# An expert kernel that moves the shared block to the front of its second half, and the gate transposes one block later

**Profile.** How to read it: one execution, slowest core, us unless ns; L and a number is a source line. 1 busy time by engine, 2 the same in 40 slices (tenths; PEclk the granted TensorE clock), 3 DMA queues, 4 the chain that set the end, 5 groups by cost and what they waited for, 6 DMA issues and landing times.

```text
span 154.1 us, 4542 instructions; the slowest of 8 cores (153.2 to 154.1 us)
## 1 busy us (share of the span) xinstructions
PE 143.6 (93%) x1762; PEld 112.4 (73%) x1762; DVE 117.7 (76%) x318; ACT 97.0 (63%) x242; POOL 63.9 (41%) x88
## 2 busy tenths in 40 slices
PE   5999999999999999999998999899999979999970
PEld 5866465767567877877765767678989769999960
DVE  2868898788975977685899779708997997687663
ACT  3438699787677877775899899706359443334410
POOL 6298489899999994598011000020110000010001
PEclk9999999999999999999999999999999999999999
DMA  3010124005589107400000000000000000001001
GB/s 101 5 27 32 55 83 92 11 0 163 136 180 244 38 21 182 94 4 0 2 4 0 0 4 2 4 4 0 0 4 0 2 2 4 0 0 38 0 0 34
DMA packets 7039, 6.07 MB, mean 39 GB/s; under 512 B 739, under 2 KB 6378, under 8 KB 7018
## 3 DMA queue, kind: packets, MB, share of 16 engines
q1 hardware_dynamic: 6640, 5.64, 14.6%
q10 hardware_dynamic: 378, 0.14, 0.4%
HBM read 5.01 MB, written 0.77 MB: 38 GB/s over the span
## 4 chain that ended last, share of the span: by engine, by line
PE 56%; issue 15%; ACT 12%; DVE 12%; POOL 3%; POOLq 1%; DVEq 0%; ACTq 0%
PE T L1080 10%; PE O L1241 8%; ACT probs L991 8%; PE S L1214 6%; PE S L1205 5%; DVE neg_max L726 4%; PE T L1318 3%; PE T L1096 3%; PE S L1288 2%; POOL qp L510 2%; PE S L1290 2%; PE S L1289 2%; PE Y L1173 1%; DVE probsT L733 1%; PE Y L1089 1%
## 5 line engine op out<-in xcount | busy, mean ns | idle before, releaser
L726 DVE TENSOR_REDUCE neg_max<-S 128x1 f32<-128x512 f32 x64 | 41.0, 684 | 12.4 <-PE S L1214 11.9
L991 ACT ACTIVATE probs<-S,neg_max 128x512 f32<-128x512 f32 x64 | 43.4, 690 | 2.8 <-DVE neg_max L726 2.7
L1080 PE MATMUL T<-ident,probs 128*128 128x128 f32 x256 | 33.7, 273 | 0.9 <-ACT probsT L999 0.6
L1080 PEld LDWEIGHTS T<-ident,probs 128*128 128x128 f32 x256 | 28.6, 141 | 2.2 <-issue 0.9
L999 ACT ACTIVATE probsT<-T 128x512 f32<-128x512 f32 x35 | 20.8, 600 | 14.0 <-PE T L1080 13.8
L481 POOL TENSOR_TENSOR stats<-stats,mhalf 128x2 f32<-128x2 f32 (+1 forms) x7 | 5.2, 746 | 57.2 <-DVE stats L615 57.2
L1038 ACT ACTIVATE act<-S,late_cols 128x256 f32<-128x256 f32 x30 | 14.2, 474 | 18.8 <-PE S L1290 18.8
L1205 PE MATMUL S<-k_stack,qc 96*32 96x512 f16 (+11 forms) x320 | 20.1, 340 | 0.9 <-ACT k_stack L982 0.4
L733 DVE COPY probsT<-T 128x512 f32<-128x512 f32 x29 | 19.7, 680 | 1.0 <-PE T L1080 1.0
L1214 PE MATMUL S<-toep,qp 128*128 128x264 f16 (+23 forms) x128 | 18.5, 267 | 0.0
L843 DVE SCALAR_TENSOR_TENSOR h_sb<-S,late_cols,act 128x256 f32<-128x256 f32 x30 | 14.5, 484 | 5.2 <-PE O L1318 3.8
(11 more groups left out here) (209 smaller groups left out, 219.9 us busy)
## 6 DMA issues: line engine op xcount, KB each, us to landing
toep<-embedding_lines_dram SPq DMA_DIRECT2D x2, 192.0 KB
k_stack<-splits_dram SPq DMA_DIRECT2D x3, 128.0 KB, 2.7
q_stack<-splits_dram SPq DMA_DIRECT2D x3, 96.0 KB, 2.4
x_in<-in_L_attn_x SPq DMA_DIRECT2D x1, 256.0 KB, 2.9
splits_dram<-h_sb SPq DMA_DIRECT2D x1, 256.0 KB, 2.0
out_dram<-xn SPq DMA_DIRECT2D x2, 128.0 KB, 1.8
splits_dram<-act SPq DMA_DIRECT2D x1, 192.0 KB, 2.6
w<-in_L_ffn_sw SPq DMA_DIRECT2D x2, 64.0 KB, 2.2
```

The lines of the kernel that those rows point to most:

```text
L726: V.tensor_reduce(neg_max[:, t:t + 1], S[t % NS][:, :], AX, ALU.max, negate=True).then_inc(s_m, 1)
L991: A.activation(probs[:, t % NE, :], S[t % NS][:, :], ACT.Exp, bias=neg_max[:, t:t + 1], accum_out=sums[:, t:t + 1]).then_inc(s_e, 1)
L1080: last = pe.transpose(bank[:, t * P:(t + 1) * P], src[:, t, :], ident[:, :])
```

**Old kernel.**

| what | before |
|---|---|
| time, median of 3 runs (lowest to highest) | 155.97 us (155.93 to 156.13) |
| the profiled execution's own time | 155.88 us |
| its span, slowest core (all cores) | 154.1 us (153.2 to 154.1) |
| TensorE (PE) busy | 143.6 us, 93% |
| VectorE (DVE) busy | 117.7 us, 76% |
| ScalarE (ACT) busy | 97.0 us, 63% |
| TensorE idle from 124 to 126 us | 0.78 us |

**Task.**

```python
def _L0_ffn_ref(x, gw, gb, w1, b1, w3, b3, w2, b2, sw1, sb1, sw3, sb3, sw2, sb2):
    xf = x.reshape(-1, DIM)                      # 128 features
    weights, indices = _gate(xf, gw, gb)         # top 4 of 32 experts, from the best 4 of 8 groups
    cw = jnp.zeros((T, E), xf.dtype).at[jnp.arange(T)[:, None], indices].add(weights)
    def body(y, p):
        w1e, b1e, w3e, b3e, w2e, b2e, we = p
        h = jax.nn.silu(xf @ w1e + b1e) * (xf @ w3e + b3e)     # 64 hidden
        return (y + we[:, None] * (h @ w2e + b2e), None)
    y, _ = jax.lax.scan(body, y0, (w1, b1, w3, b3, w2, b2, cw.T))
    z = jax.nn.silu(xf @ sw1 + sb1) * (xf @ sw3 + sb3) @ sw2 + sb2   # the shared expert, 128 hidden
    return (y + z).reshape(shape)
x = x + _layernorm(_L0_attn_ref(_layernorm(x), ...))
x = x + _layernorm(_L0_ffn_ref(_layernorm(x), ...))
```

**Patch.** The blocks of the second half are taken in the order of the first, with the shared block at m = 17 and the last routed one at m = 33. The transposes of the second half's gate weights move from m = 16 to m = 17, and in TensorE's loop from before `expert_out` to behind it. VectorE's and ScalarE's share of that step moves to m = 17 with the constant. The running number of gate weight spreads leaves out the shared blocks where they now stand.

```diff
-          logits=9, logit_max=8, gate_exp=9, gate=9, weightsT=16,
+          logits=9, logit_max=8, gate_exp=9, gate=9, weightsT=17,
...
         def spread_blocks(m):
 
-            return min(m, HALVES * BLOCKS)
+            return m - m // NB
 
         def block_of(m):
 
             n, k = m // NB, m % NB
-            return n, (k if n == 0 else (k + 1) % NB)
+            return n, k
...
                 if m < HALVES * NB:
                     if m >= EARLY:
                         expert_in(m)
-                    if m == BY["weightsT"]:
-                        weightsT(1)
                 if m >= LAG_Y:
                     expert_out(m - LAG_Y)
+                if m == BY["weightsT"]:
+                    weightsT(1)
                 if m < HALVES * NB:
                     expert_weights(m)
```

**Effect.** The kernel needs nearly the same time, 0.30% less.

The kernel after takes 155.48 us (median), against 156.06 us for the kernel before in the same comparison. The ratio is 0.9970, with a 95% interval of 0.9957 to 0.9982: 0.47 us less, at most 0.67 and at least 0.28 (the two medians by themselves are 0.58 us apart). One of the six executions of the kernel after took 173.86 us, with four cores at a granted clock of 0.82 to 0.85; it was in a slower state that single executions of other kernels here fell into as well, and the ratios compare only the executions outside of it. The forecast was 155.45 us.

What follows compares the result with a forecast made beforehand. TensorE was taken to bound the expert loop, except for a stall at the gate weights. The terms -0.78 + 0.05 + 0.2 summed to about -0.5 us, giving 155.45 us, range 155.15 to 155.85.

Steps and rivals of the forecast that it cites:

- The stall goes, and nothing else ahead of it moves: At the gate-weight transposes: VectorE's weights still ready at 125.58 us, TensorE arrives at about 126.5, so its idle time goes.
- Its size: TensorE's idle time before the second half's gate-weight transposes, claimed as 0.78 us saved.
- The new wait at the first routed spread: After the transposes: copies take 1.29 us against 1.37 us of TensorE work; 0 to 0.1 us of new waiting allowed.
- The tail's loss: Last block, now routed: one more VectorE operation of 0.41 us between the last two hidden products costs about 0.2 us.
- The spread that moves from the front to the end: On TensorE: the last block's spread costs 0.11 us, which the shared block at the front saves, so it cancels.
- The strongest way to the other side: First routed spread waits 0.8 us for late weight copies, giving the stall back; tail's 0.3 us loss remains: 156.3 us.

**Why the prediction was right, and where two errors met.**

The main cause: TensorE, which bounds the expert blocks (its row shows it busy for all of the 20 us from 126 to 146 us in the kernel before), no longer stands still for the second half's gate weights. Before, it came to the transposes of these weights 0.94 us before it could start them, as VectorE had not finished the weights. Moved one block later, the transposes find the weights ready, and with the shared expert's block put at that place (it uses no gate weights) TensorE has a block of work while ScalarE and VectorE copy the transposed weights. Neither half of this does it alone. With the new block order alone the kernel took 156.20 us against 155.95 before, with the later transposes alone 156.10; with both, 155.48 against 156.06, a ratio of 0.997 (0.9957 to 0.9982). In the traces the stretch from VectorE's last gate step (L818) to the statistics of the last output (L610) is 24.22 us before, 24.52 with the order alone, 24.51 with the transposes alone and 23.69 with both.

Point by point:

- **The stall goes, and nothing else ahead of it moves: right.** No idle time is left before the transposes. VectorE's weights were ready at 126.10 us, and TensorE started on them at 126.87. VectorE's last gate step starts 0.58 us after the last matmul of block 16's first product (x by w1 and w3), before and after.
- **Its size, forecast at 0.78 us: too small, it was worth 0.97 us.** The 0.78 is the idle time that the row of before shows, counted from the end of the matmul ahead (124.58 + 0.27) to the transposes at 125.63. But the next matmul does not have to wait for that end. In a stream the next one starts 0.11 us after the last one's start, so the transposes could have begun at 124.69, 0.94 us before they did. Starting from a standstill, they also held TensorE for 0.26 us (to 125.89), against 0.22 us in the kernel after (126.87 to 127.09). Counted over both places where the two programs differ, from the last matmul of block 16's first product to the first of block 19's, it is 4.29 us before (124.58 to 128.87) and 3.36 after (125.10 to 128.46). Of the 0.93 us less, 0.11 are the spread (L1303, which lays a block's gate weights over 128 rows) that left block 17, and 0.15 of new waiting are already taken off: 0.93 - 0.11 + 0.15 = 0.97.
- **The new wait at the first routed spread, forecast at 0 to 0.1 us and summed as 0.05: 0.15 us.** The step that missed set the way of the weights, from the transposes to the end of VectorE's low part (L827, its share of the copy), against TensorE's own work in that time: 1.29 us, taken from the trace of before, against 1.37. The way took 1.42 us (126.87 to 128.29), and TensorE's work 1.32; with 0.05 us from the low part's end to the spread, that is 1.47 - 1.32 = 0.15. The way was longer because of VectorE's queue. Before, the operation ahead of the low part ended at 126.43, and the low part followed ScalarE's copy, which ended at 126.47. After the change the hidden product of block 16 (L843) is ahead of it until 127.83, and ScalarE's copy ended at 127.67. With the transposes put 0.45 us earlier, ScalarE's copy was ready half a microsecond before VectorE's low part began, and the wait stayed at 0.15 us with the stretch at 23.69 us: it is VectorE's queue that sets it. The Trainium skill, Perfetto Trace Analysis, "Tensor Engine Instruction", says that ScalarE and VectorE are strict first-in, first-out. The trace with the earlier transposes agrees: the low part's input was there at 126.70 us, and it started at 127.21, behind the operation ahead of it, which ended at 127.17.
- **The tail's loss, forecast at 0.2 us: 0.29 us.** The last block is now a routed one, so VectorE multiplies its activation by the gate weight (L837) between the last two hidden products, and the last second product (by w2) waits. The end of the last hidden product was forecast well: 148.98 us, and it came at 148.56 with the last first product 0.41 us earlier than before, which is 148.97. The error was in when TensorE would have been free. I took the start of the last group of matmuls (148.74, with the moved spread 148.85), but it is the weight load ahead of them that waits, and in the kernel before that load started 0.12 us sooner (the loads end at 149.15, and the last four take 0.53: 148.62). With the gate multiplication of the last block left out, and its spread kept, the stretch shrank by 0.28 us, so the loss is this one operation of 0.41 us, of which about 0.12 fitted into slack.
- **The spread that moves from the front to the end cancels: right.** 0.11 us less in one place, 0.11 more in the other.
- **The sum was right because the errors met.** Forecast: -0.78 + 0.05 + 0.2 = -0.53. The traces: -0.97 + 0.15 + 0.29 = -0.53. A stall counted 0.19 us too small was made good by two new waits counted 0.1 us too small each. The mechanism was right, and that its sum fits to 0.01 us is luck. So is the forecast time of 155.45 us against 155.48, as the kernel before moved by 0.09 us between two sets of executions (155.97 and 156.06).
- **The strongest way to the other side did not come.** It was that the first routed spread would wait 0.8 us for the copies. Its mechanism is what happens when the shared block is not put in between, and there it costs more: with the old order the spread waited 1.25 us (1.47 less 0.22 of transposes), and the kernel was 0.25 us slower than before.

Another explanation was that the shared block pays by itself, since it needs one VectorE operation of 0.41 us less in the stretch where VectorE is full. The order alone was 0.30 us slower, with 0.77 us of idle time still at the transposes, so it does not. Nor does it matter here whether the transposes stand before or behind the second product of block 17: the stretch is 23.69 us with either.

What these runs cannot say is how the gain would split on the scale of whole executions: an interval there is 0.3 to 0.4 us wide, and the terms of 0.1 to 0.3 us are read from the traces alone.

**What to carry to other kernels.**

When an engine waits for a result, look at the whole chain around it: moving the consumer later only helps if what comes next does not need the consumer's output at once, and independent work must be found for that gap. Here the block that needs no gate weights was that work, and it has to be paid for at the place that it left. When the last block of a pipeline changes, count its operations on every engine, as there is nothing behind it to hide them. For a small change, measure a stretch that begins and ends just outside of what was changed: the stretch moved by 0.53 us on all cores alike, while the span of the slowest core was 154.1 us in both profiles.

**What the runs showed of the hardware.**

- A wait of a pipelined TensorE costs more than the idle time that its row shows: 0.78 us was shown and about 0.97 us came back. With the spread that waited when only the transposes were moved it is the same: 1.09 us shown, 1.25 us by start times. The Trainium skill, Perfetto Trace Analysis, "Tensor Engine Instruction", says that the end of a matmul in the profile is computed from its size and not observed; the start times are the safer base for a sum.
- The stretch from VectorE's last gate step (L818) to the last statistics (L610) repeats to 0.01 us from core to core in one kernel (24.21 to 24.22, 23.69 to 23.70), although the same cores reached its start up to 1.4 us apart in the profile after (124.30 to 125.68).
- VectorE's part of the weights' copy (L827) starts 0.52 us after the start of the operation ahead of it on VectorE, which lasts 0.48 us, in the whole change, and 0.52 us also where the transposes came 0.45 us earlier.
